# Second layer's values from 288 stacked rows, two steps side by side; values before units in three blocks; first loads and warm-up changed

### What is the reference?

```python
h = _ln(x, g1, be1)
x = _attn(h, h, Wq1, Wk1, Wv1, Wo1, bo1) + x
h = _ln(x, g2, be2)
x = _attn(h, context, Wq2, Wk2, Wv2, Wo2, bo2) + x      # context: (128, 64, 96)
h = _ln(x, g3, be3)
y = h @ Wp + bp
a, gate = (y[..., :FF_HID], y[..., FF_HID:])
x = a * jax.nn.gelu(gate, approximate=False) @ W2 + b2 + x
# in _attn: v = ctx @ Wv, heads = softmax(q k^T * scale) v, out = heads @ Wo + bo
```

### Which lines change?

In blocks 8 to 15 (`STACKED` = 8) the three products' 3 x 96 = 288 rows are stacked into 128, 128 and 32. The first product takes context-high with 32 rows of context-low under it, against weight-high with 32 of its own rows again; the second takes the other 64 rows of context-low and 64 of context-high; the third has the last 32 rows. `value_pair` makes the first two for each of the block's steps, and then the thirds, one step's on rows 0 to 31 and the other's on rows 32 to 63, into different banks. The stacked operands come from 15 copies from SBUF to SBUF on SyncE's queue; two go to weight buffers of the first layer, read there for the last time in blocks 4 and 5. Blocks 9, 11 and 13 take the values ahead of the units, and ScalarE's copies follow that order. The splits and loads of the later weights move by some blocks, and more products run as two halves (`HALVED`). At the start x's first two tiles come as two loads on two queues, the halves of the first layer's weights are contiguous in memory, and the warm-up goes from 3 products of 384 columns and 2 of 256 to 2 of 512 and 3 of 128.

```diff
--- before.py
+++ after.py
@@ -89,14 +89,24 @@
 LN_TURN_AT = {1: 2, 6: 3, 10: 4, 14: 5}
 
 
+STACKED = 2 * GPAIRS * GROUPS // 2
+
+
+def values_first(n):
+
+    return STACKED < n < BLOCKS - 2 and n % 2 == 1
+
+
 PROJ = FIRST_UNITS + [("v", 0, None, None), ("v", 1, None, None)]
 for _n in range(BLOCKS):
+    if values_first(_n):
+        PROJ += [("v", 2 * _n, None, None), ("v", 2 * _n + 1, None, None)]
     PROJ += block_units(_n)
-    if _n > 0:
+    if _n > 0 and not values_first(_n):
         PROJ.append(("v", 2 * _n, None, None))
     if _n in LN_TURN_AT and _n < LATE_TURN:
         PROJ.append(("n", LN_TURN_AT[_n], None, None))
-    if _n > 0:
+    if _n > 0 and not values_first(_n):
         PROJ.append(("v", 2 * _n + 1, None, None))
     if _n in LN_TURN_AT and _n >= LATE_TURN:
         PROJ += [("n", LN_TURN_AT[_n], None, None), ("n", LN_TURN_AT[_n], 1, None)]
@@ -135,14 +145,16 @@
 
 
 SPLITS = {1: [("wo", 0, 0)], 2: [("wo", 0, 1)], 3: [("wk", 1, 0), ("ctx", 0, 0)], 4: [("wk", 1, 1), ("ctx", 0, 1)],
-          5: [("wq", 1, 0)], 6: [("wq", 1, 1)], 7: [("wv", 1, 0)], 8: [("wv", 1, 1), ("wo", 1, 0)], 9: [("wo", 1, 1)],
+          5: [("wq", 1, 0), ("wv", 1, 0)], 6: [("wq", 1, 1)], 8: [("wv", 1, 1)], 9: [("wo", 1, 0)], 10: [("wo", 1, 1)],
           11: [("wp", 0, 0)], 12: [("wp", 0, 1)]}
-LOAD_BLOCK = {"rest": 1, "wk": 2, "wq": 3, "wv": 4, "wp": 5, "wo": 6, "w2": 7}
+LOAD_BLOCK = {"rest": 1, "wk": 2, "wq": 3, "wv": 4, "ctx_b": 5, "ctx_ac": 6, "wv_0": 7, "wo": 8, "wv_1": 9, "wp": 10,
+              "w2": 11}
+STACK_COPIES = 5
 DOWN_BANKS = 3
 PIECE = 256
 
 
-HALVED = {2: "abwx321", 3: "abyz32", 4: "abwx321", 5: "abyz3", 6: "abwx321", 7: "abyz32", 8: "abwx3210", 9: "b", 10: "abwx3210", 11: "abyz32", 12: "abw", 13: "a", 14: "ab"}
+HALVED = {2: "abwx321", 3: "abyz32", 4: "abwx321", 5: "abyz3", 6: "abwx321", 7: "abyz3", 8: "abwx3210", 9: "aby32", 10: "abwx3210", 11: "abyz3210", 12: "abwx", 13: "ayz", 14: "ab"}
 
 
 def pieces(block, kind):
@@ -151,7 +163,7 @@
         return [slice(0, GTOK // 2), slice(GTOK // 2, GTOK)]
     return [slice(0, GTOK)]
 
-WARM_UP = ((3, 3), (2, 2))
+WARM_UP = ((2, 4), (3, 1))
 
 
 def f32(ap):
@@ -208,6 +220,8 @@
         c_raw = sb("c_raw", [P, TOK])
         c_hi, c_lo = sb("c_hi", [P, TOK], F32R), sb("c_lo", [P, TOK], F32R)
 
+        c_second, c_third = w_hi["wk", 0], w_lo["wk", 0]
+        wv_second, wv_third = w_hi["wq", 0], w_lo["wq", 0]
         queries, keys = sb("queries", [P, CHUNKS, GTOK]), sb("keys", [P, CHUNKS, GTOK])
         vals = sb("vals", [P, 2, HCOL])
         probs = sb("probs", [P, 2, 4, P])
@@ -231,8 +245,10 @@
         x_loaded = [sem(f"x_loaded{i}") for i in range(3)]
         w_loaded = {(n, a): sem(f"{n}{a}_loaded") for n in ("wq", "wk", "wv", "wo") for a in (0, 1)}
         half_loaded = {(n, half): sem(f"{n}_half{half}_loaded") for n in ("wk", "wq", "wv") for half in (0, 1)}
+        x_second_loaded = sem("x_second_loaded")
         params_loaded = sem("params_loaded")
         ctx_loaded, wp_loaded, w2_loaded, b2_loaded = (sem(f"{n}_loaded") for n in ("ctx", "wp", "w2", "b2"))
+        ctx_stacked, wv_stacked = sem("ctx_stacked"), [sem(f"wv_half{half}_stacked") for half in (0, 1)]
         stored = sem("stored")
         const_made = sem("const_made")
 
@@ -329,16 +345,27 @@
         def _(sp):
             def load_half(n, src, half):
                 cols = slice(half * HCOL, (half + 1) * HCOL)
-                sp.dma_start(w_raw[n][:, cols], src[0][:, cols]).then_inc(half_loaded[n, half], 16)
+                sp.dma_start(w_raw[n][:, cols], src[0][half]).then_inc(half_loaded[n, half], 16)
 
             def behind_scores(n):
                 sp.wait_ge(scores_full, 2 * n + 2)
+
+            def move(dst, src, done):
+                sp.dma_start(f32(dst), f32(src)).then_inc(done, 16)
+
+            def stack_wv(half):
+                cols, hi, lo = slice(half * HCOL, (half + 1) * HCOL), w_hi["wv", 1], w_lo["wv", 1]
+                move(hi[CTX:P, cols], hi[0:32, cols], wv_stacked[half])
+                move(wv_second[0:64, cols], hi[32:CTX, cols], wv_stacked[half])
+                move(wv_second[64:P, cols], lo[0:64, cols], wv_stacked[half])
+                for r in (0, 1):
+                    move(wv_third[32 * r:32 * r + 32, cols], lo[64:CTX, cols], wv_stacked[half])
 
             def load_w(n, src, a):
                 rows = P if n == "wo" or n == "wq" else CTX
                 sp.dma_start(w_raw[n][0:rows, :], src[a]).then_inc(w_loaded[n, a], 16)
 
-            sp.dma_start(xs[:, 0:2, :], x[:, 0:2, :]).then_inc(x_loaded[0], 16)
+            sp.dma_start(xs[:, 0:1, :], x[:, 0:1, :]).then_inc(x_loaded[0], 16)
             load_half("wk", wk, 0)
             sp.dma_start(xs[:, 2:4, :], x[:, 2:4, :]).then_inc(x_loaded[1], 16)
             load_half("wq", wq, 0)
@@ -361,11 +388,25 @@
             behind_scores(LOAD_BLOCK["wv"])
             sp.wait_ge(split_lo["wv"], lo_ready("wv", 0, 1))
             load_w("wv", wv, 1)
-            behind_scores(LOAD_BLOCK["wp"])
-            sp.dma_start(wp_raw[:, :], wp).then_inc(wp_loaded, 16)
+            behind_scores(LOAD_BLOCK["ctx_b"])
+            sp.wait_ge(split_lo["ctx"], 2 * PIECES_HALF)
+            move(c_second[0:64, :], c_lo[32:CTX, :], ctx_stacked)
+            move(c_second[64:P, :], c_hi[0:64, :], ctx_stacked)
+            behind_scores(LOAD_BLOCK["ctx_ac"])
+            move(c_hi[CTX:P, :], c_lo[0:32, :], ctx_stacked)
+            for r in (0, 1):
+                move(c_third[32 * r:32 * r + 32, :], c_hi[64:CTX, :], ctx_stacked)
+            behind_scores(LOAD_BLOCK["wv_0"])
+            sp.wait_ge(split_lo["wv"], lo_ready("wv", 1, 0))
+            stack_wv(0)
             behind_scores(LOAD_BLOCK["wo"])
             sp.wait_ge(split_lo["wo"], lo_ready("wo", 0, 1))
             load_w("wo", wo, 1)
+            behind_scores(LOAD_BLOCK["wv_1"])
+            sp.wait_ge(split_lo["wv"], lo_ready("wv", 1, 1))
+            stack_wv(1)
+            behind_scores(LOAD_BLOCK["wp"])
+            sp.dma_start(wp_raw[:, :], wp).then_inc(wp_loaded, 16)
             behind_scores(LOAD_BLOCK["w2"])
             sp.dma_start(w2_sb[:, :, :], w2).then_inc(w2_loaded, 16)
             sp.dma_start(b2_row[:, :], b2.partition_broadcast(P)).then_inc(b2_loaded, 16)
@@ -489,6 +530,7 @@
 
         @block.scalar
         def _(act):
+            act.dma_start(xs[:, 1:2, :], x[:, 1:2, :]).then_inc(x_second_loaded, 16)
             act.dma_start(params_sb[:, :], params).then_inc(params_loaded, 16)
             act.wait_ge(const_made, 1)
             act.activation(table_out[:, :], minus_half[:, 0:1], ACT.Copy)
@@ -586,6 +628,17 @@
                 if n > 0:
                     heads_high(a - 2)
                     heads_high(b - 2)
+                if values_first(n):
+                    exp(a)
+                    proj_copy(("v", a, None, None))
+                    proj_copy(("v", b, None, None))
+                    exp(b)
+                    if n in SUM_TURN_AT:
+                        sum_copy(SUM_TURN_AT[n])
+                    for unit in units:
+                        proj_copy(unit)
+                    probsT_copy(n)
+                    continue
                 at = 1 - n % 2 if n > 1 else n
                 ahead = 1 if n == 0 or n % 2 and n - 1 in LN_TURN_AT else 2
                 for unit in units[:at]:
@@ -644,6 +697,8 @@
                 for i in tiles:
                     if k < SUM_NORM and i == first:
                         dve.wait_ge(x_loaded[k], 16)
+                    elif k == 0:
+                        dve.wait_ge(x_second_loaded, 16)
                     if k >= SUM_NORM and i == first:
                         dve.wait_ge(res_done, k - SUM_NORM + 1)
                     dve.bn_stats(stats[:, i, :], xs[:, g * GPAIRS + i, :]).then_inc(raw_stat, 1)
@@ -879,6 +934,30 @@
                                        w_hi["wv", a][rows, heads], w_lo["wv", a][rows, heads])
                 mm.then_inc(proj_full, 1)
 
+            def value_pair(n):
+                if n == STACKED:
+                    pe.wait_ge(ctx_stacked, 16 * STACK_COPIES)
+                if n in (STACKED, STACKED + GPAIRS // 2):
+                    pe.wait_ge(wv_stacked[step_of(2 * n)[3]], 16 * STACK_COPIES)
+                steps = (2 * n, 2 * n + 1)
+                for s in steps:
+                    m = NTH["v", s, None, None]
+                    a, g, i, half = step_of(s)
+                    cols = slice(g * GTOK + i * P, g * GTOK + (i + 1) * P)
+                    wait(pe, proj_done, m - BANKS + 1)
+                    heads = slice(half * HCOL, (half + 1) * HCOL)
+                    pe.matmul(proj_ps[m % BANKS][:, :], c_hi[:, cols], w_hi["wv", 1][:, heads], start=True, stop=False)
+                    for part in pieces(n, "ab"[s % 2]):
+                        heads = slice(half * HCOL + part.start, half * HCOL + part.stop)
```

(47 more changed lines are left out.)

### What did one profiled run look like?

One profiled execution on the slowest core, in us unless ns is written; L12 is line 12 of the kernel. 1 busy time (PEld: TensorE's weight loads), 2 busy tenths in 40 slices (PEclk: granted clock), 3 DMA queues, 4 the chain that ended last, 5 costly groups with the idle time before them and its releaser, 6 DMA issues.

```text
span 173.9 us, 7437 instructions; the slowest of 8 cores (170.8 to 173.9 us)
## 1 busy us (share of the span) xinstructions
PE 168.7 (97%) x3181; PEld 154.0 (89%) x3181; DVE 137.8 (79%) x302; ACT 113.3 (65%) x212; POOL 76.4 (44%) x136
## 2 busy tenths in 40 slices
PE   6899999999999999999999999999999999999994
PEld 3599887999999999999898899999998988999994
DVE  0658897979797989898969898878799989796852
ACT  3245879666866686778666867786668676766330
POOL 1377389975455006398650054841000656023300
PEclk9999999999999999999999999999999999999999
DMA  5920053304030304030000000000000000000012
GB/s 88 246 90 4 0 176 101 94 6 126 0 98 0 124 0 128 0 79 4 4 2 6 0 4 4 4 0 8 0 4 0 8 0 6 2 4 4 17 43 60
DMA packets 3824, 6.70 MB, mean 39 GB/s; under 512 B 560, under 2 KB 1968, under 8 KB 3792
## 3 DMA queue, kind: packets, MB, share of 16 engines
q1 hardware_dynamic: 3648, 6.23, 12.9%
q10 hardware_dynamic: 144, 0.01, 0.1%
HBM read 5.71 MB, written 0.52 MB: 36 GB/s over the span
## 4 chain that ended last, share of the span: by engine, by line
PE 88%; DVE 6%; DMA 2%; issue 2%; POOL 1%; DVEq 0%; POOLq 0%
PE proj_ps L829 15%; PE proj_ps L831 14%; PE proj_ps L830 13%; PE scores_ps L932 9%; PE heads_ps L960 8%; PE heads_ps L946 5%; PE sum_ps L981 4%; PE sum_ps L985 4%; PE sum_ps L983 3%; PE heads_ps L1038 3%; DMA xs<-in_x 2%; DVE probs L687 1%; PE scores_ps L829 1%; PE scores_ps L831 1%; PE scores_ps L830 1%
## 5 line engine op out<-in xcount | busy, mean ns | idle before, releaser
L553 ACT ACTIVATE heads_hi<-heads_ps 128x512 fp32r<-128x512 f32 x32 | 17.4, 595 | 22.1 <-PE heads_ps L960 22.1
L390 POOL TENSOR_TENSOR var_eps<-mean_var,eps_sb 128x2 f32<-128x2 f32 (+1 forms) x8 | 1.7, 208 | 56.4 <-DVE mean_var L657 56.4
L520 ACT ACTIVATE vals<-proj_ps 128x512 f32<-128x512 f32 x32 | 19.1, 603 | 11.2 <-PE proj_ps L831 10.1
L679 DVE TENSOR_REDUCE row_max<-scores_ps 128x8 f32<-128x512 f32 x32 | 20.6, 684 | 5.0 <-PE scores_ps L932 5.0
L702 DVE TENSOR_TENSOR probs<-probs,row_inv 128x512 f32<-128x512 f32 x32 | 21.7, 719 | 0.0
L693 DVE TENSOR_REDUCE row_sum<-probs 128x8 f32<-128x512 f32 x32 | 20.8, 677 | 0.7 <-ACT probs L547 0.3
L708 DVE COPY probsT<-heads_ps 128x512 f32<-128x512 f32 x16 | 11.0, 690 | 12.4 <-PE heads_ps L946 12.2
L524 ACT ACTIVATE queries<-proj_ps 128x512 f32<-128x512 f32 x32 | 18.7, 603 | 3.1 <-PE proj_ps L831 2.1
L687 DVE TENSOR_TENSOR probs<-scores_ps,row_max 128x512 f32<-128x512 f32 x32 | 20.6, 681 | 0.1
L715 DVE TENSOR_TENSOR heads_lo<-heads_ps,heads_hi 128x512 fp32r<-128x512 f32 x32 | 20.5, 680 | 0.0
L524 ACT ACTIVATE keys<-proj_ps 128x512 f32<-128x512 f32 x32 | 18.6, 601 | 2.5 <-PE proj_ps L831 2.2
(11 more groups left out here) (145 smaller groups left out, 467.2 us busy)
## 6 DMA issues: line engine op xcount, KB each, us to landing
wo_raw<-in_wo SPq DMA_DIRECT2D x2, 512.0 KB, 4.6
wk_raw<-in_wk SPq DMA_DIRECT2D x2, 256.0 KB, 5.7
wq_raw<-in_wq SPq DMA_DIRECT2D x2, 256.0 KB, 6.6
wv_raw<-in_wv SPq DMA_DIRECT2D x2, 256.0 KB, 4.9
wq_raw<-in_wq SPq DMA_DIRECT2D x1, 512.0 KB, 4.3
wp_raw<-in_wp SPq DMA_DIRECT2D x1, 512.0 KB, 4.3
out_y<-xs SPq DMA_DIRECT2D x8, 64.0 KB, 1.6
c_raw<-in_ctxT SPq DMA_DIRECT2D x1, 384.0 KB, 6.0
```

What stands on the lines that cost most here:

```text
L679: dve.tensor_reduce(top, sc, AX_X, ALU.max).then_inc(max_done, 1)
```

### How long did it take before?

| | |
|---|---|
| time, median of 3 runs | 173.79 us (173.63 to 174.78) |
| profiled execution, own time | 175.68 us |
| its span on the slowest core | 173.9 us (cores: 170.8 to 173.9) |
| PE busy | 168.7 us, 97% of the span |
| VectorE (DVE) busy | 137.8 us, 79% |
| ScalarE (ACT) busy | 113.3 us, 65% |
| GpSimd (POOL) busy | 76.4 us, 44% |
| chain that ended last | PE 88%, DVE 6%, DMA 2%, issue 2%, POOL 1% |
| longest waits of PE | 1.6 us for the identity matrix, 0.8 us for the first norm, 0.2 us for the last block's subtraction |
| granted TensorE clock | 1.000 on all cores |

### What happened to the run time?

Run time went up by 2.4%.

The changed kernel takes 178.21 us (median of five runs, 177.98 to 179.82 us; a sixth, in which cores of one die had a lower granted clock, took 193.08 us and counts in no comparison here) against 174.00 us for the kernel before, a ratio of 1.0238 with a 95% interval of 1.020 to 1.028: slower by 2.4%, where 0.6% faster was forecast.

A forecast was written before the change was run, and what follows sets the result against it. The prediction took TensorE, busy for 97% of the span, to bound the kernel. From 173.8 us it took 0.6 us for the values and 0.4 us for the start, giving 172.8 us, range 171.2 to 174.2 us.

The forecast's parts named there:

- copies, moved splits and the new order cost nothing: 15 copies and moved splits have blocks of slack; the order in blocks 9, 11, 13 delays the second exponential little: nothing.
- Halving products, which was called neutral: Running products as two halves was taken to be neutral, with no time in the sum.
- four products and two thirds side by side are 1.2 us, two changes of tile size 0.2 us, and a pair becomes cheaper by 0.03 to 0.08 us: Values, eight blocks: overlapping thirds save 1.9 us, tile-size changes cost 1.6 us; about 0.3 us stays, 0.6 us taken.
- The price of a change: Values, blocks 8 to 15: each tile-size change loses 0.10 us, going to 32 rows and coming back, 0.2 us per pair.
- the start gives 0.4 us: Kernel start: shorter warm-up frees TensorE some 0.45 us earlier, earlier x 0.2 us more; about half counted, 0.4 us.
- TensorE bounds the kernel, so what it saves or adds shows one for one: Wherever the change acts, TensorE is busy 97% of the span, so its savings and additions should show fully.
- The way to slower that I named: Shorter warm-up leaves a gap, clock rises 2 us later, thirds don't overlap: 175.5 us; slower by over 1% given 0.06.

### Why was the prediction wrong?

**The main cause.** In blocks 8, 10 and 12 the change puts the two values of a block directly behind each other and behind the projections of keys or queries, and so makes TensorE stand still, which no term of the forecast had. With three banks for projections, the second value has to wait until ScalarE has copied keys out: in blocks 8 and 10 it started 0.56 and 0.60 us behind the products ahead of it instead of 0.23. And in block 11, TensorE's next 256 instructions came too late: from one start to the next 1.3 to 1.8 us passed in the middle of the heads (products of the turned probabilities and the values). Blocks 8 to 13 took 3.95 us more than before (56.59 against 52.64 us). With the pair moved between the two parts of the output projection, and nothing else altered, the kernel took 176.1 instead of 178.2 us: block 8 fell from 9.13 to 8.78 us and block 11 from 10.49 to 8.88 us. That single move gives back 2.0 of the 3.95 us, more than any other part.

That the standstill is missing code was shown in another way too. With the program made 140 instructions shorter ahead of block 8, by leaving products of blocks 4 to 7 whole, block 11 took 8.88 us, and blocks 5 and 7 of the first layer lost 0.7 and 1.0 us. In all these kernels TensorE stopped at instruction numbers of the same remainder by 256, to within one, and one 16 KB packet per 256 instructions is what the page shows (25 packets for 6,500). Each such stop ended 2.2 to 2.9 us behind the start of its packet. Loading the late weights early again changed nothing (block 11: 10.48 us), and ordinary products in place of the stacked ones (10.32 us) or the old order of values and units in blocks 9, 11 and 13 (10.17 us) left the standstill where it was.

**The step: copies, moved splits and the new order cost nothing.** This is the step that failed. The order was priced in blocks 9, 11 and 13 alone, where values go ahead of units, and there it does cost little, under 0.1 us in blocks 9 and 13. That the two values also come together in blocks 8, 10 and 12 was put at nothing without a word. I had looked at ScalarE's exponentials and didn't ask what each value waits for: of which bank it is the next user, and when that bank is copied out. In the old order of these blocks two parts of the output projection (1.4 us) stood between the two values, and this hid the copy. The 15 copies and the moved loads cost nothing that a run showed; the moved splits weren't tested by themselves. Halving products, which was called neutral, cost 0.08 to 0.09 us a block where it could be told apart (blocks 4 and 6); the halvings that the change adds weren't.

**The step: four products and two thirds side by side are 1.2 us, two changes of tile size 0.2 us, and a pair becomes cheaper by 0.03 to 0.08 us.** The mechanism was right and one size in it was wrong. The thirds do run side by side, 0.50 us for both and 0.49 us for one. The step into them cost 0.10 us and the step out of them 0.11 us, as counted. But from their start to the next product's was 0.43 us instead of the 0.23 that a full product takes in a stream, and these 0.20 us were in no term. The price of a change came from the start of a run of 64-row products, and it says nothing of how long a single product of another tile size holds the stream; why it is 0.43 us stays open. The Trainium skill, TensorEngine Tiling (Array Packing), Key Properties, says that changing the tiling mode drains TensorE. This case's trace fits that, with 0.4 us lost for there and back. With ordinary products of 96 rows in the same places, each of blocks 8 to 13 was 0.16 to 0.18 us shorter. So stacking costs 1.0 us in these blocks, where it was to save 0.3 to 0.6 us in eight: the pair of thirds with its two steps takes 0.64 us, the two ordinary products in its place 0.46 us.

The Trainium skill, TensorE: Matmul & The Clock Gate, Why this matters for your kernels, says that products of 32 rows in different row groups run concurrently. This case's trace agrees, by the 0.50 us for two.

**The step: the start gives 0.4 us.** Built alone on the kernel before, the new start gave a ratio of 1.003 (0.998 to 1.008): nothing that can be told from zero, and a gain of 0.4 us is just outside. TensorE did start its first projection 0.3 us earlier (median of the cores), but the first queries were made at 9.22 against 9.19 us. On core 0 TensorE waited in between for the norm's low part, which VectorE made no earlier than before. I had looked at what TensorE was busy with and not at the next thing it would wait for.

**The step: TensorE bounds the kernel, so what it saves or adds shows one for one.** This held for what was added. TensorE's busy time rose by 0.8 us between the two pages, the rest was standstill, and the block times show both in full.

**The way to slower that I named** (a late rise of the clock and thirds that don't overlap, 175.5 us) wasn't it. The thirds overlapped, and the first products reached their later pace of 0.12 us from start to start at 7.7 to 9.0 us on the eight cores, no later than before (7.6 to 10.8 us).

**What is left of the difference.** Of the 3.95 us in blocks 8 to 13, the code's standstill in block 11 is 1.6 us (10.49 less 8.88), the tile changes are 1.0 us, and the bank in block 8 is 0.35 us. Of the last 1.0 us, 0.4 us is in block 10, whose second value started 0.37 us late for its bank; the move of the pair didn't give this back, as the output projection then waited 0.32 us for the heads' low part. Another 0.55 us is in block 12, where TensorE also stopped for code, by 0.3 to 0.6 us on every core. In the shorter program, with no such stop there, block 12 was only 0.16 us shorter and its second value waited for the bank instead, so most of this is the bank, hidden behind the code.

A packet usually starts soon behind the instruction 256 ahead of its first one. Why the one wanted in block 11 starts 5.7 us behind it when the second value has waited for a bank, and 2.7 us when it hasn't, stays open. That moving the pair ends both is shown; that the wait holds up the transfer is argued only, and something else can hold one up too: in the shorter program the packet for block 5 started 3.1 us behind that instruction, in block 4, where TensorE waited for no bank.

### What carries over to other kernels?

Before two producers are put side by side, ask for each which buffer it takes and when that is copied out; work that stood between them may have been what hid the copy. Price narrow tiles by a whole round trip, into them, through them and out again: here that was 0.4 us beyond the stream's pace for one pair, and the saving of one product (0.23 us) doesn't pay for it. And in a program of thousands of short instructions, an "issue" gap in the middle of a run without semaphores may be code that hasn't arrived: count the instructions up to it, and see if gaps share a remainder. An "issue" gap at the first product of a run can be a wait for a semaphore: one of 0.47 us ended 0.09 us behind the copy of VectorE that the product reads.

### What did the runs show of the hardware that I had not expected?

TensorE's code came in packets of 16 KB, 256 instructions, and TensorE stood still when one started too late. In block 11, with the packet's start 0.4 to 1.1 us ahead of its first instruction, 1.3 to 1.8 us passed from one start to the next, and TensorE went on 2.2 to 2.7 us behind the packet's start. In block 12, with 1.5 to 2.2 us ahead, it lost 0.3 to 0.6 us. At some 1,450 such limits (the first instruction of a packet) in eight traced kernels, none was passed sooner than 2.1 us behind the packet's start. A run of turns, scores and heads, 288 instructions in 2.7 us, uses more than one packet, so that a limit in the heads or close behind them is the dangerous place: with blocks 4 to 7 left whole, the packet for block 7 started within 1 us of the instruction 256 ahead, and block 7 still lost 1.0 us.

The standstill in block 11 had three lengths on the eight cores, by which the block took 10.2, 10.5 or 10.75 us, about 0.27 us apart. Halving products, which leaves the columns as they are, moves these limits: one such edit moved a loss of 1.6 us out of one block and 0.7 and 1.0 us into two others.
